# One register fetch per four stores on SyncE, and one power for two units of edges on GpSimd

**Trace summary.** The page is one execution under the profiler, slowest core; times in us unless marked ns, Lnnn a source line. Parts: engine busy times, 40 slices in busy tenths (PEclk is TensorE's granted clock), DMA queues, the critical chain, the costliest instruction groups (busy, mean ns, idle before and its releaser), DMA issues. The chain is left out here.

```text
span 2461.8 us, 57316 instructions
## 1 busy us (share of the span) xinstructions
PE 1787.7 (73%) x9925; PEld 1400.1 (57%) x9926; DVE 1825.3 (74%) x7665; ACT 1289.5 (52%) x4815; POOL 1381.3 (56%) x1409
## 2 busy tenths in 40 slices
PE   4437788885489888999999525667777555549998
PEld 3324555553256666666666424455555455449998
DVE  6687888886799899898999314566777666537777
ACT  1101222221378788887888445555555532018888
POOL 1087877878246656555656678888888750001111
PEclk8566666666699899898989656767777777765555
DMA  6846555554446555555556333445566642239998
GB/s 239 341 76 128 114 112 123 118 104 68 100 130 176 163 160 161 157 163 157 166 158 169 109 68 77 92 105 118 125 134 133 130 110 71 68 120 295 304 309 275
DMA packets 335946, 364.71 MB, mean 148 GB/s; under 512 B 101289, under 2 KB 242935, under 8 KB 333895
## 3 DMA queue, kind: packets, MB, share of 16 engines
q1 hardware_dynamic: 228855, 259.98, 35.5%
q0 software_dynamic: 52928, 63.19, 14.5%
q10 hardware_dynamic: 53904, 39.21, 5.5%
HBM read 205.02 MB, written 157.16 MB: 147 GB/s over the span
## 5 line engine op out<-in xcount | busy, mean ns | idle before, releaser
L1350 POOL DMA_INDIRECT rec<-up_edge_s,up_put x392 | 403.2, 1029 | 330.2 <-issue 238.4
L1647 POOL DMA_INDIRECT l_raw<-node_msg,l_raw x392 | 384.2, 980 | 112.7 <-issue 96.2
L1810 ACT ACTIVATE l_msgs<-l_raw,l_inv_len 128x193 f32<-128x193 f32 x392 | 146.5, 445 | 277.4 <-POOL l_inv_len L1655 157.7
L1752 PE MATMUL ps_sum<-l_msgs,l_hots 128*128 x392 | 130.3, 475 | 216.9 <-DMA sum<-l_sums 131.2
L410 POOL DMA_INDIRECT sum<-l_combined,l_put x144 | 252.2, 1751 | 57.8 <-issue 52.8
L399 POOL DMA_INDIRECT l_taken<-child_proj,l_take x148 | 154.4, 1043 | 156.0 <-DVE l_take L878 111.2
L1752 PEld LDWEIGHTS ps_sum<-l_msgs,l_hots 128*128 128x128 f32 x392 | 95.5, 274 | 240.0 <-issue 239.6
L380 PE MATMUL ps_sum<-l_taken,l_marks 128*128 128x128 bf16 x1080 | 110.2, 293 | 117.9 <-DMA l_taken<-child_proj,l_take 117.7
L1961 PE MATMUL ps_sum<-we_s,out_edge_t 65*128 65x128 f32 x784 | 187.6, 421 | 0.0
L1961 PEld LDWEIGHTS ps_sum<-we_s,out_edge_t 65*128 65x128 f32 x784 | 179.0, 333 | 0.5 <-issue 0.3
L1685 DVE TENSOR_TENSOR l_hots<-w_s,l_node_in 128x256 f32<-128x256 f32 x392 | 164.7, 421 | 15.7 <-issue 10.5
(11 more groups left out here) (298 smaller groups left out, 5358.5 us busy)
## 6 DMA issues: line engine op xcount, KB each, us to landing
sum<-l_sums SPq DMA_DIRECT2D x392, 97.0 KB
out_s_s<-sum SPq DMA_DIRECT2D x98, 388.0 KB, 4.8
node_msg<-up_msg_s SPq DMA_DIRECT2D x98, 258.0 KB
sum<-zeros_big ACTq DMA_DIRECT2D x14, 1792.0 KB, 9.5
up_x_s<-in_x SPq DMA_DIRECT2D x98, 256.0 KB, 3.0
up_s_s<-sum SPq DMA_DIRECT2D x98, 256.0 KB
out<-out_res_s SPq DMA_DIRECT2D x98, 256.0 KB, 3.5
up_edge_s<-in_edges SPq DMA_DIRECT2D x98, 132.0 KB, 3.1
```

The costliest lines, as they stand in the source:

```text
L1350: nc.gpsimd.indirect_dma_start(rec[:, :], bass.IndirectOffsetOnAxis(ap=put[:, u.c4, k:k + 1], axis=0), edge_s[:, u.c4, k * RW:(k + 1) * RW ...
L1647: nc.gpsimd.indirect_dma_start(raw[:, u.c, k, 0:TW], None, node_msg[:, :], bass.IndirectOffsetOnAxis(ap=raw[:, u.c, k, TW + EC:TW + EC + 1 ...
L1752: nc.tensor.matmul(step_banks[c][:, 0:MW], hots[:, h % 2, c, :], msgs[:, bass.ds(slots[c], MW)], start=True, stop=True).then_inc(step_done, 1)
L1810: nc.scalar.activation(msgs[:, (u.c * G + k) * MW:(u.c * G + k) * MW + TW + EC], raw[:, u.c, k, 0:TW + EC], ACT.Copy, scale=inv_len[:, u.c ...
```

**Starting point.**

| what | value |
|---|---|
| median of three runs | 2461.99 us (2459.96 to 2476.42) |
| the profiled execution | 2463.55 us, its span 2461.8 us |
| TensorE, VectorE, ScalarE, GpSimd busy over the span | 73%, 74%, 52%, 56% |
| granted TensorE clock, mean | 0.737 |
| GpSimd busy in 50 us, between 1450 and 1950 us | 40.7 to 41.0 us in each stretch |
| GpSimd busy in 50 us, 1950, 2000, 2050, 2100 us onward | 30.2, 19.6, 3.2, 0.0 us |
| TensorE busy in the same four stretches | 26.6, 29.1, 27.7, 24.5 us |

**Task.**

```python
# layer 1, with x the output of layer 0 (50000 x 128), edge_attr 50000 x 64
h = jnp.maximum(_layernorm(x, axis=-1), 0.0)
msg = jnp.concatenate([h[src], edge_attr], axis=1)
msg = l2_normalize(msg, axis=1)
sums = jax.ops.segment_sum(msg, dst, num_segments=n_nodes)
counts = jax.ops.segment_sum(ones, dst, num_segments=n_nodes)
agg = sums / jnp.maximum(counts, 1.0)[:, None]
out = agg @ W.T + b
x = x + l2_normalize(out, axis=1)
```

**Change tried.**

- SyncE's loop read four slot numbers in one fetch for each four buckets, and then one more value, the step that a store has to wait for, in a fetch of its own ahead of each store. Now one fetch reads all eight values. The two tables exchange places for that (`sums_due` and `stores_due`), the loop body holds two fours of buckets, and the wait for the sum stands ahead of the wait for the older store.
- TensorE read the four store counts that it waits for in four fetches, one in each of the last four steps of every second group; now it does so in one, after step 5. It has a no-operation after each of the four waits.
- GpSimd raised four lengths per partition to the power for each unit; now it does eight for two units, at every second unit. To allow for that, the record loads run six units ahead for five, the gathers four for three, and ScalarE's sums of squares two for one; ScalarE waits on the count of pairs.

```diff
--- before.py
+++ after.py
@@ -229,8 +229,8 @@
         rec_rows = sb("rec_rows", [P, TILES], I32)
         node_base, keep = sb("node_base", [P, STEPS]), sb("keep", [P, STEPS])
         step_plan = sb("step_plan", [P, GROUPS, HALF], I32)
-        first_steps, sums_due = step_plan[0:1, :, 0:G], step_plan[0:1, :, G:2 * G]
-        last_slots, stores_due = step_plan[32:33, :, 0:G], step_plan[32:33, :, G:2 * G]
+        first_steps, stores_due = step_plan[0:1, :, 0:G], step_plan[0:1, :, G:2 * G]
+        last_slots, sums_due = step_plan[32:33, :, 0:G], step_plan[32:33, :, G:2 * G]
         msg_slots = step_plan[64:65, :, :]
         tiles_due, steps_due = sb("tiles_due", [1, GROUPS], I32), sb("steps_due", [1, UNITS], I32)
 
@@ -1081,9 +1081,9 @@
                     return row.rearrange("a (g c) -> a g c", c=G)
 
                 nc.vector.tensor_scalar(last_slots, by_four(step_f[32:33, 1:TILES + 1]), 1.0, None, ALU.subtract)
-                nc.vector.tensor_copy(sums_due, by_four(step_f[0:1, 1:TILES + 1]))
+                nc.vector.tensor_copy(sums_due, by_four(step_f[32:33, 1:TILES + 1]))
                 for c in range(G):
-                    ins = nc.vector.tensor_scalar(stores_due[:, :, c], bucket_i[32:33, HALF:STEPS + 1:HALF],
+                    ins = nc.vector.tensor_scalar(stores_due[:, :, c], bucket_i[0:1, HALF:STEPS + 1:HALF],
                                                   float(2 * G - 1 - c), None, ALU.add)
                 ins.then_inc(plan, 1)
                 dve.wait_ge(plan, 11)
@@ -1588,7 +1588,7 @@
 
             squares = inv_cnt[:, 0:G * (EC + 1)].rearrange("p (k d) -> p k d", k=G)
             over = inv_cnt[:, G * (EC + 1):G * (EC + 3)].rearrange("p (c k) -> p c k", c=2)
-            minus_half = inv_cnt[:, G * (EC + 3):G * (EC + 4)]
+            minus_half = inv_cnt[:, G * (EC + 3):G * (EC + 5)]
             msgs = pb("msgs", [P, MSG_RING * MW])
             first_nodes, nodes = pb("first_nodes", [P, STEPS]), pb("nodes", [P, 2, HALF])
             same, node_no = pb("same", [P, STEPS]), w1_s
@@ -1613,17 +1613,18 @@
                 for c in range(G):
                     sp.sem_inc(bucket_out[c], 16)
                 all_sums = sums[:, :, :, :].rearrange("p r c f -> p (r c f)")
-                with sp.Fori(0, TILES // G) as n:
-                    _, slots = nc.values_load_multi_w_load_instructions(
-                        last_slots[:, bass.ds(n, 1), :].rearrange("a g c -> a (g c)"),
-                        engines=[mybir.EngineType.SP], min_val=0, max_val=(RING * HALF - 1) * MW,
-                        skip_runtime_bounds_check_because="a slot is a step's number modulo the ring")
-                    for c in range(G):
-                        sums_by = sp.value_load(sums_due[:, bass.ds(n, 1), c], min_val=1, max_val=STEPS)
-                        sp.wait_ge(bucket_out[c], n * 16 + 16)
-                        sp.wait_ge(summed, sums_by)
-                        sp.dma_start(sum1[bass.ds(n * UNIT + c * P, P), :],
-                                     all_sums[:, bass.ds(slots[c], MW)]).then_inc(bucket_out[c], 16)
+                with sp.Fori(0, TILES // (2 * G)) as n:
+                    for q in (n * 2, n * 2 + 1):
+                        _, now = nc.values_load_multi_w_load_instructions(
+                            step_plan[32:33, bass.ds(q, 1), :].rearrange("a g c -> a (g c)"),
+                            engines=[mybir.EngineType.SP], min_val=0, max_val=(RING * HALF - 1) * MW,
+                            skip_runtime_bounds_check_because="a slot is a step's number modulo the ring, and "
+                                                              "a bucket's last step is one of the steps")
+                        for c in range(G):
+                            sp.wait_ge(summed, now[G + c] & 1023)
+                            sp.wait_ge(bucket_out[c], q * 16 + 16)
+                            sp.dma_start(sum1[bass.ds(q * UNIT + c * P, P), :],
+                                         all_sums[:, bass.ds(now[c], MW)]).then_inc(bucket_out[c], 16)
                 for c in range(G):
                     sp.wait_ge(bucket_out[c], TILES // G * 16 + 16)
 
@@ -1638,7 +1639,7 @@
                 pool.wait_ge(set_up, 1)
 
                 def step(at):
-                    if u := at.ahead(3):
+                    if u := at.ahead(4):
                         if due(u.n):
                             pool.wait_ge(msg_ready, (u.r - 7) * G)
                         pool.wait_ge(rec_in[u.c], u.n * 16 + 16)
@@ -1649,13 +1650,15 @@
                                 bass.IndirectOffsetOnAxis(
                                     ap=raw[:, u.c, k, TW + EC:TW + EC + 1].bitcast(I32), axis=0)
                             ).then_inc(got[u.c], 16)
-                    if u := at.ahead(0):
+                    if (u := at.ahead(0)) and u.c % 2 and due(u.r):
                         pool.wait_ge(squared, u.r + 1)
                         pool.nop(nofuse=True)
-                        nc.gpsimd.tensor_tensor(inv_len[:, u.c4, :], len2[:, u.c4, :], minus_half[:, :],
-                                                ALU.pow).then_inc(inv_ready, 1)
-
-                run_units(pool, step, 3, 6, WIDE)
+                        nc.gpsimd.tensor_tensor(
+                            inv_len[:, u.c4 - 1:u.c4 + 1, :].rearrange("p u k -> p (u k)"),
+                            len2[:, u.c4 - 1:u.c4 + 1, :].rearrange("p u k -> p (u k)"), minus_half[:, :],
+                            ALU.pow).then_inc(inv_ready, 1)
+
+                run_units(pool, step, 4, 6, WIDE)
 
             @block.vector
             def _(dve):
@@ -1754,12 +1757,14 @@
                                              start=True, stop=True).then_inc(step_done, 1)
                             if c == 3 and h + 1 < groups:
                                 now = slots_of(g + 1)
-                            if refill and 3 < c < 4 + G:
-                                buckets.append(pe.value_load(stores_due[:, bass.ds(g - 2, 1), c - G], min_val=16,
-                                                             max_val=16 * (TILES // G + 1)))
+                            if refill and c == 5:
+                                _, buckets = nc.values_load_multi_w_load_instructions(
+                                    stores_due[:, bass.ds(g - 2, 1), :].rearrange("a g c -> a (g c)"),
+                                    engines=[mybir.EngineType.PE], min_val=16, max_val=16 * (TILES // G + 1),
+                                    skip_runtime_bounds_check_because="a quarter of the buckets, and one more")
+                                buckets = [count & 2047 for count in buckets]
                         for c, count in enumerate(buckets):
                             pe.wait_ge(bucket_out[c], count)
-                        if buckets:
                             pe.nop(nofuse=True)
 
                 turn(0, TURN_GROUPS)
@@ -1769,14 +1774,17 @@
 
             @block.scalar
             def _(act):
+                def pairs(u, d):
+                    return u.n * (WIDE // 2) + (u.c + d) // 2 + 1
+
                 def step(at):
-                    if u := at.ahead(5):
+                    if u := at.ahead(6):
                         if due(u.n):
                             act.wait_ge(msg_ready, (u.r - 7) * G)
                         act.dma_start(raw[:, u.c, :, TW:RAW], rec[:, :].rearrange(
                             "(g p k) d -> g p k d", p=P, k=G)[bass.ds(u.r, 1)].rearrange(
                                 "a p k d -> (a p) k d")).then_inc(rec_in[u.c], 16)
-                    if u := at.ahead(1):
+                    if u := at.ahead(2):
                         _, steps = nc.values_load_multi_w_load_instructions(
                             first_steps[:, bass.ds(u.r, 1), :].rearrange("a g c -> a (g c)"),
                             engines=[mybir.EngineType.Activation], min_val=0, max_val=STEPS - 1,
@@ -1789,7 +1797,7 @@
                         ins.then_inc(named, 1)
                         act.wait_ge(got[u.c], (u.n + 1) * 16 * G)
                         if due(u.n4):
-                            act.wait_ge(inv_ready, u.r - 3)
+                            act.wait_ge(inv_ready, pairs(u, -4))
                         for k in range(G):
                             ins = nc.scalar.activation(squares[:, k, :], raw[:, u.c, k, D:D + EC + 1],
                                                        ACT.Square, accum_out=len2[:, u.c4, k:k + 1])
@@ -1804,14 +1812,14 @@
                         if due(u.r - 7):
                             act.wait_ge(step_done, act.value_load(steps_due[0:1, bass.ds(u.r - 8, 1)],
                                                                   min_val=1, max_val=STEPS))
-                        act.wait_ge(inv_ready, u.r + 1)
+                        act.wait_ge(inv_ready, pairs(u, 0))
                         act.wait_ge(named, u.r + 1)
                         for k in range(G):
```

(2 more changed lines are left out.)

**Outcome.** Run time went down by 2.7%.

The kernel after takes 2400.78 us (median of four runs, 2389.27 to 2408.11) against 2466.39 us before (four runs, 2459.96 to 2476.42): a ratio of 0.9726, with a 95% interval of 0.9671 to 0.9781, so about 66 us less. The profiled execution took 2397.81 us, its span 2396.1 us.

The account below looks back on a forecast made before the run. GpSimd was taken to bound the walk up to about 1900 us, then SyncE's stores: 2462 - 75 (stores) - 12 (GpSimd's power) = 2375 us, 8 in 10 between 2325 and 2420 us.

Parts of the forecast that it names:

- The main cause: Late walk, after about 1900 us: SyncE's stores, 1.42 us each, set the pace; fewer fetches gain near 75 us.
- The price of a fetch: SyncE's store loop: one fetch costs an estimated 0.5 us, so a store falls from 1.42 to about 0.95 us.
- The rival, the landing of the store four buckets earlier: SyncE's late stores: this landing, not fetches, sets the pace; with a dearer power about 2487 us; no separate chance given.
- The next limit: Late walk: VectorE's own floor takes over, about 0.7 us a step with waiting; some 350 steps take about 255 us.
- the one for GpSimd: GpSimd up to about 1900 us: a power of eight frees 0 to 0.5 us a unit, some 50 units; 12 us taken.
- TensorE's one fetch: TensorE in the late walk: one fetch for four helps the pace too; no size of its own given.

**Why the prediction was right, and where it was off.**

The prediction was 2375 us, between 2325 and 2420, with 0.91 for faster by over 1%. The time is 2401 us and the ratio 0.9726, so the direction and the range held; the forecast gain of 87 us came out as 66.

- **The main cause was named rightly.** SyncE's own register fetches, with the range checks that go with them, set the pace of the stores from about 1850 us to the end of the walk, and so of TensorE, which waits for slots to be stored. With only SyncE's store loop changed the kernel took 2407 us against 2469. With only the separate fetch ahead of each store put back into the changed kernel it took 2453 us. A store costs SyncE 1.49 us before, 1.41 us with those fetches put back, and 0.93 us after.
- **The price of a fetch was right in the sum and not in its parts.** The prediction took 0.5 us for one fetch and so 1.42 us a store falling to 0.95; the 1.42 divides a row of sixteen stores by sixteen where it holds fifteen intervals, 1.49 us each. A separate fetch measures 0.48 us, but its load is only 0.26 us: the rest are register operations and a check of the value's range, which the change's one fetch skips. The prediction left out that the change takes these checks away too. By the trace the loads account for 0.17 us a store; no run took away the checks alone.
- **The rival, the landing of the store four buckets earlier, did not bind.** Before, between 1850 and 2100 us, SyncE issued 168 stores without any wait, and after it waited for a landing once, 0.4 us.
- **The next limit was VectorE, as forecast, but the time of its step was taken too short.** The prediction took 0.7 us a step, of which 0.41 + half of 0.42 is work, and from that 255 us for some 350 steps after 1850 us that took 335. From 1850 us to the last store the kernel before takes 343 us (to 2193) for 365 steps and the one after 277 us (to 2127) for 366: 66 us gained for 75 forecast, and 0.757 us a step. What was left out is the start of VectorE's loop, some 5 us at every 64 steps, which could hide in the waits for stores before. With a turn of 128 steps the kernel takes 2377 us, and a step 0.715 us for 0.764.
- **That the miss here is only 9 us is luck.** VectorE's late steps took 22 us more than forecast (277 for 255), but before the change they had taken 8 us more as well (343 for 335), and the prediction's own 335 - 255 = 80 us were put down as 75 (while 350 steps of 0.7 us are 245 us, not 255).
- **The term that failed outright is the one for GpSimd.** The prediction took 12 us for the power of two units at once, over some 50 units that GpSimd would bound up to about 1900 us. Alone it gives a ratio of 1.0013, and the change without it takes 2401.0 us for 2400.8. A power of eight lengths costs 1.69 us for 2 x 1.07, and the unit falls by about a quarter of a microsecond, but the first power starts 10 us later after the first gather, because a pair needs two units and the gathers run one unit further ahead. By the 250th step, at about 1720 us, the lost start has been made good and VectorE sets the pace. The prediction had priced the saving for each unit and not the later start.
- **TensorE's one fetch**, which the prediction said would help, gains nothing alone (1.0003). On top of the changed store loop it shortens the walk from 709.7 to 708.6 us in the two profiles.

So of the 87 us, 12 for GpSimd and 9 for VectorE did not come, which leaves 66; the last 4 us of the 26 between 2375 and 2401 are the kernel before itself, whose median with one more run is 2466 us for 2462.

**What to carry to other kernels.**

An engine that only issues transfers can be the bottleneck without ever showing as busy: look at its queue's own waits, and where it waits for nothing over a long stretch, divide the stretch by its transfers, list the instructions of the line ahead of each one, and cut them: register fetches, which are cheaper together (0.70 us for a load of eight values, 0.26 us for one), and the range checks that come with each fetch. Price the lead-in when work is batched: pairs that spare a quarter of a microsecond a unit can lose 10 us before the first result. Before sizing the gain, find the next limit with all its fixed parts, such as the restart of its loop, since the waits that are to go may be hiding them.

**What had not been expected of the hardware.**

- On SyncE a register load of one value takes 0.26 us, of four 0.36 to 0.43 us (medians of two kernels) and of eight 0.70 us, so a load has a large fixed part. A separate fetch with its range check and register operations costs 0.48 us: a store takes 1.41 us with them and 0.93 us without.
- A restart of VectorE's loop stops it for 3.1 us and soon after for another 1.8 to 2.3 us when the body has 64 steps. With 128 steps only the stop of 3.1 us appears.
- On GpSimd a power of eight values in each partition takes 1.69 us and one of four 1.07 us, which by these two points is 0.155 us a value and about 0.45 us fixed.
- TensorE's one fetch for four changes the granted clock far more than the time. From 1850 to 2100 us, with only SyncE's store loop changed and then with TensorE's one fetch as well (GpSimd as before the change in both), the rows read (granted clock is the third figure from the end, 0.5 the level of 1.2 GHz and 1.0 that of 2.4 GHz, so these are means of both):

```profile
1850.00:2100.00 250.00, 190.90 (x654) 149.37 (x654) 189.30 (x571) 112.40 (x568) 148.82 (x150) 0.75 0.52 127
```

```profile
1850.00:2100.00 250.00, 176.10 (x652) 115.20 (x650) 189.11 (x571) 108.78 (x550) 146.22 (x146) 0.91 0.51 126
```

The passes are 654 and 652: at a clock of 0.91 for 0.75 TensorE is busy for 176 us for 191 and gets no further, as VectorE sets the pace. With the stores still slow the same edit leaves the clock at 0.75 for 0.74.
